# fp32 marks and interleaved adds in a graph layer's edge sums

## The diff under test

The marks beside the scatters are made by six comparisons of 128 columns of the fp32 iota instead of one comparison of 768 columns in bf16. The three adds of a group are taken apart: the first stands before the picks, the second between their two halves, and the third behind them. The register loads of the adds' windows stand behind the marks.

```diff
-                v.tensor_tensor(one_b[:, k % HO, :, :], iota_cb[:, :].unsqueeze(1).to_broadcast([P, CB, P]),
-                                rel_b[:, k % 2, :, :].rearrange("p b q -> p (b q)").unsqueeze(2).to_broadcast([P, CB, P]),
-                                ALU.is_equal).then_inc(b_one, 1)
+                for c in range(CB):
+                    last = v.tensor_scalar(one_b[:, k % HO, c, :], iota_c[:, :], rel_b[:, k % 2, c // QB, c % QB:c % QB + 1],
+                                           None, ALU.is_equal)
+                last.then_inc(b_one, 1)
...
                 for k in ks:
-                    for d, make in ((ADD, add_sums), (MARK, one_hot), (CAP, cap), (0, score)):
...
+                    if valid(k, MARK, BESIDE) and (beside or isinstance(i, int)):
+                        one_hot(*place(k, MARK))
+                    if adding:
+                        w = windows_of(*place(k, ADD))
+                    if valid(k, CAP):
+                        cap(*place(k, CAP))
+                    if adding:
+                        to, slot = place(k, ADD)
+                        g = to * KT + slot
+                        dve.wait_ge(b_sum, g + 1)
+                        since(dve, b_added, g)
+                        added = steps.put(add_block(w, 0))
+                    if scoring:
+                        pick_scores(i, k, 0)
+                    if adding:
+                        steps.after(added)
+                        added = steps.put(add_block(w, 1))
+                    if scoring:
+                        picked = pick_scores(i, k, 1)
+                    if adding:
+                        steps.after(added)
+                        add_block(w, 2).then_inc(b_added, 1)
+                    if scoring:
+                        score(i, k, picked)
                     if records and k % 2 == 0:
                         mark_records(ALONE + 1 + i, k // 2)
```

More of the change, by code:

```diff
@@ L1150, in one_hot, with pick_scores, score @@
                 since(dve, b_onew, g + 1 - HO)
-                v.tensor_tensor(one_b[:, k % HO, :, :], iota_cb[:, :].unsqueeze(1).to_broadcast([P, CB, P]),
-                                rel_b[:, k % 2, :, :].rearrange("p b q -> p (b q)").unsqueeze(2).to_broadcast([P, CB, P]),
-                                ALU.is_equal).then_inc(b_one, 1)
-            def score(i, k):
+                for c in range(CB):
+                    last = v.tensor_scalar(one_b[:, k % HO, c, :], iota_c[:, :], rel_b[:, k % 2, c // QB, c % QB:c % QB + 1],
+                                           None, ALU.is_equal)
+                last.then_inc(b_one, 1)
+            def pick_scores(i, k, half):
                 p, g = k % 2, i * KT + k
[L1158 to L1161, removed]
+                if half == 0:
+                    since(dve, b_wg, g - 1)
+                dve.wait_ge(b_got[half], g + 1)
+                for c in range(half * GB, (half + 1) * GB):
                     last = v.scalar_tensor_tensor(junk_b[:, c, :], iota_c[:, 0:R], rows_b[:, k, c // QB, c % QB, C_TYPE:ROW],
-                                                  bank[5 + c // GB][:, (c % GB) * R:(c % GB + 1) * R],
+                                                  bank[5 + half][:, (c % GB) * R:(c % GB + 1) * R],
                                                   ALU.is_equal, ALU.mult, accum_out=sel_b[:, p, c:c + 1])
-                    if c == GB - 1:
-                        last.then_inc(b_picked, 1)
-                link(last)
+                if half == 0:
+                    last.then_inc(b_picked, 1)
+                else:
+                    return steps.put(last)
+            def score(i, k, picked):
+                p, g = k % 2, i * KT + k
+                steps.after(picked)
                 link(v.scalar_tensor_tensor(sc_b[:, p, :], sel_b[:, p, :], c_all[:, 0:1],
@@ L1177, in cap, with windows_of, add_block @@
                 v.tensor_scalar(cap_b[:, p, :], wg_b[:, p, :], TOP, None, ALU.min).then_inc(b_cap, 1)
[L1179 to L1191, removed]
+            def windows_of(i, k):
+                return entries(ENG.DVE, "s", 1, (i * KT + k) * GS, GS, NW - 1)
+            def add_block(w, b):
+                here = acc[:, ds(w[b], 1), :].rearrange("p o c -> p (o c)")
+                return v.tensor_tensor(here, here, bank[7][:, b * ACC:(b + 1) * ACC], ALU.add)
             def steps_of(i, ks=range(KT), beside=True):
@@ L1196, in steps_of, with place, valid @@
                 steps.turn(i, 4 * KT + (3 * HA if records else 0), 1 if beside else BOTH + 1)
+                def place(k, d):
+                    return i + (k + d) // KT, (k + d) % KT
+                def valid(k, d, end=SUMS):
+                    return not isinstance(i, int) or 0 <= i * KT + k + d < end
                 for k in ks:
-                    for d, make in ((ADD, add_sums), (MARK, one_hot), (CAP, cap), (0, score)):
[L1199 to L1205, removed]
+                    adding, scoring = valid(k, ADD), valid(k, 0)
+                    if valid(k, MARK, BESIDE) and (beside or isinstance(i, int)):
[22 more added lines that the diff above has]
+                        score(i, k, picked)
                     if records and k % 2 == 0:
```

## The program it belongs to

```python
score = W_h_i @ a1 + W_r_h_i_r @ a2 + W_h_j @ a3
lrelu = jnp.where(score > 0, score, ALPHA * score)
edge_e = jnp.exp(-lrelu)
e_rowsum = jax.ops.segment_sum(edge_e, src, num_segments=N)[:, None]
h_local = jax.ops.segment_sum(edge_e[:, None] * W_h_j, src, num_segments=N)
h_local = h_local / e_rowsum
```

## Where the time went without the edit

| what | value |
|---|---|
| time, median of 3 runs | 2728.86 us (2728.35 to 2730.56) |
| the profiled execution's own time | 2734.13 us |
| its span | 2732.3 us |
| busy: PE, PEld, DVE, ACT, POOL | 65%, 55%, 62%, 35%, 72% |
| POOL scatters (L750), 832 | 917.3 us, mean 1103 ns |
| DVE marks beside scatters (L1151), 120 | 114.5 us, mean 954 ns |
| DVE adds (L1187), 540 | 157.0 us, 92.9 us idle before them in "issue" |
| POOL marks (L763), 360 | 209.2 us, mean 601 ns |

### Profiler output for the unedited kernel

The page is one execution under the profiler, slowest core; times in us unless marked ns, Lnnn a source line. Parts: engine busy times, 40 slices in busy tenths (PEclk is TensorE's granted clock), DMA queues, the critical chain, the costliest instruction groups (busy, mean ns, idle before and its releaser), DMA issues.

```text
span 2732.3 us, 62766 instructions
## 1 busy us (share of the span) xinstructions
PE 1787.6 (65%) x13921; PEld 1491.5 (55%) x13922; DVE 1685.8 (62%) x6702; ACT 955.0 (35%) x2685; POOL 1968.3 (72%) x2127
## 2 busy tenths in 40 slices
PE   2777654438888888888788577555555555555554
PEld 2555433327777777667677433555555555555554
DVE  6754451118777777777677675556565565565654
ACT  1622212217767777677788675000000000000000
POOL 0777777777777777777899611777777777777774
PEclk8865656559999999999999888777777777777766
DMA  3022222225444444443333345222222222222225
GB/s 88 20 57 66 52 63 53 54 68 133 115 114 116 117 117 112 112 123 104 88 107 105 91 182 212 55 55 54 55 55 54 55 54 54 55 55 54 55 54 80
DMA packets 397064, 226.26 MB, mean 83 GB/s; under 512 B 276854, under 2 KB 362896, under 8 KB 396970
## 3 DMA queue, kind: packets, MB, share of 16 engines
q1 hardware_dynamic: 344490, 119.28, 18.9%
q0 software_dynamic: 52480, 105.88, 14.1%
HBM read 140.75 MB, written 87.57 MB: 84 GB/s over the span
## 4 chain that ended last, share of the span: by engine, by line
PE 27%; issue 23%; DVE 19%; POOL 14%; DMA 6%; DVEq 4%; ACT 4%; SPq 2%; ACTq 0%; POOLq 0%
PE bank L1507 26%; POOL rows_d L750 12%; DMA rows_d<-area,idx_a 5%; DVE xs L1289 5%; DVE onehots L1162 4%; DVE area L1187 3%; ACT onehots L1425 3%; DVE onehots L1281 3%; DVEq L420 2%; POOL work L763 1%; DVEq L1187 1%; DVE cap_b L1177 1%; DVE sc_b L1168 1%; SPq L575 1%; PE bank L1668 1%
## 5 line engine op out<-in xcount | busy, mean ns | idle before, releaser
L750 POOL DMA_INDIRECT rows_d<-area,idx_a x832 | 917.3, 1103 | 261.8 <-issue 251.7
L801 POOL DMA_INDIRECT area<-msg_d,rec_c x808 | 763.8, 945 | 355.5 <-issue 348.2
L1507 PE MATMUL bank<-area,onehots 128*128 128x128 f32 x3232 | 574.5, 355 | 460.1 <-DVE onehots L1281 232.2
L1507 PEld LDWEIGHTS bank<-area,onehots 128*128 128x128 f32 x3232 | 545.8, 265 | 489.4 <-issue 485.3
L1507 PE MATMUL bank<-table,work 128*128 x5736 | 564.8, 229 | 35.2 <-issue 30.4
L1507 PEld LDWEIGHTS bank<-table,work 128*128 128x128 bf16 x5736 | 435.0, 99 | 160.5 <-issue 63.2
L1289 DVE TENSOR_TENSOR xs<-xs,bank 128x256 f32 x808 | 338.0, 418 | 225.7 <-PE bank L1507 109.9
L1425 ACT ACTIVATE onehots<-work,cap_b 128x128 f32<-128x128 bf16 x1080 | 334.8, 392 | 103.9 <-DVE cap_b L1177 98.6
L1507 PE MATMUL bank<-xs,onehots 128*128 128x130 f32 x2160 | 296.3, 289 | 101.0 <-DVE area L1187 100.4
L1281 DVE TENSOR_SCALAR onehots<-table,rel_c 128x256 f32<-128x256 f32 x808 | 248.5, 368 | 145.8 <-PE bank L1507 140.0
L1507 PEld LDWEIGHTS bank<-xs,onehots 128*128 128x128 f32 x2160 | 265.7, 197 | 117.1 <-issue 96.8
(11 more groups left out here) (217 smaller groups left out, 1589.1 us busy)
## 6 DMA issues: line engine op xcount, KB each, us to landing
xs<-rows_d SPq DMA_DIRECT2D x540, 132.0 KB
msg_d<-area SPq DMA_DIRECT2D x49, 512.0 KB, 2.6
rec_a<-rec_d SPq DMA_DIRECT2D x832, 2.5 KB
rows_d<-area,idx_a POOLq DMA_INDIRECT x832
rec_c<-rec_d SPq DMA_DIRECT2D x808, 2.5 KB
area<-msg_d,rec_c POOLq DMA_INDIRECT x808
out_x<-xs SPq DMA_DIRECT2D x1, 3072.0 KB
xs<-in_x SPq DMA_DIRECT2D x6, 448.0 KB, 6.4
```

The source lines that it names most:

```text
L750: nc.gpsimd.indirect_dma_start(out=rows_d[0:E + (PARTS - 1) * TAIL, :], out_offset=bass.IndirectOffsetOnAxis(ap=idx_a[:, j, c:c + 1], axis=0),
L801: nc.gpsimd.indirect_dma_start(out=msg_c[:, g, j, :], out_offset=None, in_=msg_d[:, :], in_offset=bass.IndirectOffsetOnAxis(ap=rec_c[:, g, ...
L1507: return t_.matmul(o, l, r, start=start, stop=stop)
```

## Forecast, written ahead of the run

A closed loop through TensorE and VectorE was to replace GpSimd's scatters as the limit: 13.8 us a pair instead of 11.95, 111 us more, plus 35 to 60 us later; forecast 2875 us, range 2790 to 2950.

## Timing with the edit

Change in run time: +6.7%.

The changed kernel takes 2912.3 us (median of 4 runs, 2909.96 to 2914.26) against 2728.8 us: a ratio of 1.0671, 95% interval 1.0652 to 1.0689. It is slower by some 183 us.

What follows compares the result with a forecast made beforehand.

Steps and rivals of the forecast that it cites:

- a loop that the order of the adds closed: Beside the scatters: weighted sums, scores, picks with two adds, weighted sums become one serial loop, 13.3 us a pair before the exponential.
- The size of the pair: Two steps beside the scatters: about 13.8 us instead of 11.95, with the scatters no longer setting the pace.
- 3.05 us from scores to weighted sums: In each step: 0.8 us until half the scores are done, 2.1 for six picks and two adds, 0.15 releasing TensorE.
- 0.5 us for the exponential: Added per pair: ScalarE's copy of the turned marks stands ahead of the exponential that cap and picks wait for.
- the 111 forecast: Stretch beside the scatters: 60 pairs at 1.85 us more each, 111 us more.
- the step that failed: VectorE's marks beside the scatters: six fp32 comparisons save some 0.9 us of scatter time a pair, cost perhaps 0.3 us more.
- the other side of the forecast: The loop has unseen slack, GpSimd stays the limit, 60 times 0.9 us less gives about 2675 us; faster given 0.12.
- The later stretch: 60 groups without scatters: loop some 5.0 us against 3.72, 66 us more, of which 35 to 60 us counted.
- The adds' register loads: Beside the scatters: register loads (0.5 us) and waits between adds leave VectorE's path.

## Looking back

### Why the prediction was right in direction and size, and where it missed

**The main cause: a loop that the order of the adds closed.** It was forecast that the last add, moved behind the picks, would put weighted sums, scores, picks and adds in series. It did, and this is what made the kernel slower. With all three adds put ahead of the picks again, and nothing else undone, the changed kernel took 2742.3 us instead of 2912.3; with the order changed and the old bf16 marks the kernel took 2908.2 us. The clock is not the main cause: with the adds ahead of the picks again, TensorE's granted clock from 700 to 1290 us was 0.90, as in the changed kernel, and the time still fell. Nor is it the marks and the cap standing ahead of the first add, which that run keeps. TensorE waited 330.4 us for the adds, before the change 100.4 us. The adds themselves cost as much as ever (155.7 against 157.0 us); what changed is when they release the one PSUM bank that the next sums write.

**The size of the pair.** Forecast were 13.8 us, made of 4.98 and 2.19 us from weighted sums to scores, 3.05 us from scores to weighted sums twice, and 0.5 us for the exponential. Measured are 4.96 and 2.19 us, 3.08 us in the steps without the exponential's wait, 3.47 us in the others, and 13.7 us together. The terms could be read in the kernel before, because TensorE's own work per step did not change. Within the 3.47 us the exponential was sized too small and the rest too large: with ScalarE's exponential put ahead of its copy of the turned marks these steps took 2.74 us, so its wait was worth 0.73 us and not 0.5. That the two errors nearly cancel is luck.

**What the sum left out.** Forecast was 1.85 us a pair, 111 us for 60. An undisturbed pair did cost 1.8 us more, but the average one 2.77 us (14.57 against 11.80). Two things lie in the gap. First, the clock: from 700 to 1290 us it was 0.90, before 0.97, and the weighted sums of the stretch took 224.3 us instead of 193.5. In steps at full clock twelve of their matmuls took 1.58 us, at the lower one 2.80 to 2.94 us. In a pair it is mostly the short step (the one without the picked rows) that becomes longer by it: with the bf16 marks back, where the stalls named next are gone, one such step took 7.26 us at a clock of 0.79 and 5.67 us at full clock, while a long step took 7.94 us at 0.76 and 8.16 us at full clock. Secondly VectorE stood still for 40.6 us in all ahead of the marks, of which a part is hidden in its wait for TensorE: a short step with such a stall took 6.84 us instead of 5.68. How the gap divides can be told roughly. The stretch as a whole grew by 145.6 us, 35 us more than the 111 forecast. With the bf16 marks back it was 11.7 us shorter, so about 12 of the 35 us go with the fp32 marks and their stalls. The other 23 us stay without them; the clock fits, but that it is all of them was not shown. (The stretch did not grow by 60 times 2.77 us: near its end the kernel before had one gap of 15.7 us between weighted sums that the changed one does not have, and the last steps, which have no scatters, took 4.4 us before and 4.5 us now.) All this is why the time came out 37 us above the forecast of 2875 us, though within its range.

**The marks: the step that failed.** It was forecast that six fp32 comparisons would relieve the scatters by 0.9 us a pair and lengthen VectorE's path by perhaps 0.3 us. The relief is real: a scatter under the marks takes 1.00 us instead of 1.66, and with the fp32 marks put alone into the kernel before, the mean scatter from 700 to 1290 us took 1033 ns instead of 1174, which is 1.1 us for the eight of a pair. In the kernel before, the two scatters of a pair that started under a bf16 comparison of 768 columns ended some 0.85 us behind its end (905.61 behind 904.76, 913.03 behind 912.19 us), though one had started 0.14 and the other 0.59 us into it. The Trainium skill, page "SBUF — State Buffer", section "SBUF: two separate sides", says that GpSimd writes the descriptors of its DMAs through a port that it shares with VectorE, and that certain VectorE instructions, those with two inputs in SBUF among them where the GpSimd operation reads SBUF too, hold it exclusively until they end. By that rule a comparison that doesn't hold it lets the scatter pass, and the trace agrees (1.66 us under bf16, 1.00 us under fp32); that the port is the reason is not shown by a run here. But with the fp32 marks alone the kernel took 2764.9 us, 1.0114 of before. The marks of one group took 1.33 us there on average instead of 0.95, so VectorE's path grew by some 0.8 us a pair and not by 0.3. This longer path then sets an undisturbed pair, at 11.6 us: VectorE waits for no other engine in it, and only some 0.5 us of "issue" ahead of each group's adds. So only 0.35 us of the 0.9 were left, and stalls of 3 us took back more than that: the average pair from 700 to 1290 us took 12.55 us against 11.80. The forecast had no such stall. So the other side of the forecast, 2675 us if the loop had slack, would not have come about either: with the loop open, fp32 marks and early register loads together took 2742.3 us, no less than the kernel before.

**The later stretch.** Behind the scatters 35 to 60 us more were forecast, of which the 2875 us count the 35. Measured are 36 us, 4.42 us a group against 3.81 by GpSimd's marks. The size is luck in part. The loop's terms (2.3 us from sums to scores, 3.05 us from scores to sums) add up to 5.35 us; they were put at 5.0 without a row for the difference, and 5.0 is 1.3 us above the 3.72 us of before, or 77 us for 60 groups, not the 1.1 us and 66 us of the forecast. Measured are 1.8 us from sums to scores and 2.7 us from scores to sums, so both terms were too long, and the low end of the range made up for it.

**Register loads and interleaving.** The adds' register loads did leave VectorE's path: the "issue" ahead of the adds, 92.9 us before, is gone. Between the kernel with the fp32 marks alone (2764.9 us) and the one that also has marks, register loads and cap ahead of the adds, but all adds ahead of the picks (2742.3 us), lie 23 us. What the register loads alone are worth of these was not measured. In the changed kernel this gain is hidden, because VectorE waits for TensorE.

### What to carry to other kernels

Before an instruction that releases a buffer is moved behind a wait, write down the cycle through all engines: which wait of this step does the release now stand behind, and does that wait depend, through the other engine's fixed order, on the release of the step before? Here each engine had slack, the moved adds were no longer than before, and yet the period rose by 1.8 us a pair, because two steps of lookahead became one. The length of such a loop can be read from the trace of the kernel before, term by term; then allow for steps in which TensorE's clock is lower, here 0.90 on average instead of 0.97.

### What the runs showed of the hardware that was not expected

**A stall once per turn of a loop.** In all four kernels with fp32 marks one of the two queues that the profile calls instruction queues moved 116 packets (0.95 MB), and in both with bf16 marks 55 packets (0.45 MB). Only the former show VectorE standing still for some 3 us ahead of its marks or adds, whichever its step begins with, about once per turn of its loop of eight steps: 12 times some 58 us apart, 40.6 us in all in the changed kernel, against 5.3 us with the bf16 marks back. The loop's body has 40 comparisons more. That the longer body has to be loaded again in every turn fits this, but was only argued: no run changed the body's length by anything else. In the changed kernel most of it is hidden in the wait for TensorE: with the bf16 marks back the stretch beside the scatters was 11.7 us shorter in the profiled executions, and the ratio moved only from 1.0671 to 1.0649, with intervals that overlap.

**The clock is lower in some steps.** Steps with a clock of 0.74 to 0.81 stand among others at 1.00, with the same work. In the changed kernel twelve matmuls took 2.80 us after TensorE had idled 1.58 us, but 1.58 us after it had idled 1.66 and 2.50 us, and 1.61 us after 3.67 us. So the idle time just ahead doesn't tell when the clock falls. Nor was the closed loop needed for it: with the adds ahead of the picks again the clock from 700 to 1290 us was 0.90 too. The Trainium skill, page "TensorE: Matmul & The Clock Gate", section "Part 1: The HAM clock gate (the "warmup" mystery)", says that the clock has two levels, 1.2 and 2.4 GHz, and that an engine that was not busy gets the lower one. The trace agrees on the levels: twelve matmuls of one kind took 1.58 us at full clock and up to 2.94 us below it.
